# Bias rows added by other engines, norms and transposes in pieces, sums taken from products, and another order of the first transfers, in a one-core graph transformer kernel

## The edit

Seven things are done:

- Bias rows of the first product, of the layers and of q, k and v are no longer products. A transfer repeats each row on all 128 partitions (`rows`); VectorE adds it on the way out of PSUM (ahead of the statistics in the layers), and GpSimd adds the second matrix's row to `nodes` beforehand. The edge bias arrives turned (`bec`) by a transfer of single floats instead of by twelve small products.
- The table for the products that stay is loaded last, after chunk 7, and is split by GpSimd instead of VectorE.
- The first and the last norm, their transposes and copies go in pieces of 1, 2 and 3 tiles instead of two halves.
- ScalarE issues the first third of chunk 0, ahead of the two index vectors; SyncE issues the rest as one transfer.
- In the choice, the rows are centred, and the transposing product has a diagonal of 1/std and 1/std itself as a 129th column, which gives the sums over the rows; it replaces VectorE's reductions.
- In the norm after the experts, the mean of the new rows is worked out from sums that accumulate in passes which run anyway, and one pass of ScalarE; the centred rows are then written before the statistics.
- ScalarE instead of VectorE copies the second half of those transposes, VectorE instead of ScalarE takes q, k and v out, and the transfer of the long vectors (`vecs`) waits for v's copy too.

```diff
-            sp.dma_start(ring[:, 0, 0:CH // 2], chunks[0][:, 0:CH // 2]).then_inc(S("front0_loaded"), 16)
-            sp.dma_start(ring[:, 0, CH // 2:CH], chunks[0][:, CH // 2:CH]).then_inc(S("slot0"), 16)
+            sp.dma_start(ring[:, 0, CH // 3:CH], chunks[0][:, CH // 3:CH]).then_inc(S("slot0"), 16)
             load(1, 1)
             sp.dma_start(edg, edge.rearrange("(p t) k -> p t k", t=ET)).then_inc(S("edge_loaded"), 16)
             sp.dma_start(con[:, K_EPS:N_CST], cst[:, K_EPS:N_CST]).then_inc(S("we_loaded"), 16)
-            sp.dma_start(bsrc[:, 0:D], bias_rows[:, 0:D]).then_inc(S("bias_loaded"), 16)
-            sp.dma_start(selb[:, 0:P], sel[:, 0:P]).then_inc(S("sel0_loaded"), 16)
+            def rows(o, first, n):
+                return sp.dma_start(o, bias_rows[first:first + n, 0:D].rearrange("(a r) v -> a r v", a=1)
+                                    .broadcast_to([P, n, D]))
+            rows(rows1[:, 0:2, :], B_BN, 2).then_inc(S("bn_loaded"), 16)
             sp.dma_start(we, w_edge.rearrange("p (k f) -> p k f", k=2)).then_inc(S("we_loaded"), 16)
-            sp.dma_start(be_s, be_row).then_inc(S("we_loaded"), 16)
+            sp.dma_start(bec[:, :], be_row.rearrange("a (k p) -> p (a k)", p=P), allow_slow_non_contiguous=True
+                         ).then_inc(S("we_loaded"), 16)
             load(2, 2)
-            sp.dma_start(selb[:, P:N_BIAS * P], sel[:, P:N_BIAS * P]).then_inc(S("sel_loaded"), 16)
             load(3, 3)
             sp.dma_start(col[:, :], cols).then_inc(S("cols_loaded"), 16)
             load(4, 4)
-            sp.dma_start(bsrc[:, D:3 * D], bias_rows[:, D:3 * D]).then_inc(S("bias2_loaded"), 16)
-            for c in range(5, SLOTS):
-                load(c, c)
+            load(5, 5)
+            rows(b2_rows[:, 0:1, :], B_B2, 1).then_inc(S("bias_loaded"), 16)
+            load(6, 6)
+            load(7, 7)
+            rows(rows1[:, 2:4, :], B_B1 + 1, 2).then_inc(S("rows_loaded"), 16)
+            rows(b2_rows[:, 1:3, :], B_B2 + 1, 2).then_inc(S("rows_loaded"), 16)
+            sp.dma_start(bsrc, bias_rows).then_inc(S("rows_loaded"), 16)
+            rows(vec[:, 0:3, :], B_QKV, 3).then_inc(S("rows_loaded"), 16)
+            sp.dma_start(selb[:, :], sel).then_inc(S("sel_loaded"), 16)
             with sp.Fori(1, C_FFN // SLOTS) as r:
                 for k in range(SLOTS):
...
                          .rearrange("p (a v) -> p a v", a=6)).then_inc(S("vec_loaded"), 16)
...
-            busy(B[0], 4, selx, 2 * P)
+            pe.wait_ge(S("selx_set"), 4)
+            for i in range(3):
+                pe.wait_ge(S("xn_ready"), i + 1)
+                transposes(piece(xn, i), (B[6], B[7], B[4])[i]).then_inc(S("xn_tr"), 1)
+            busy(B[0], 1, selx, 2 * P)
             pe.wait_ge(S("xnT0_saved"), 1)
-            ring_unit(0, 0, B[2], xnT, start=True, stop=False, ks=FRONT)
+            ring_unit(0, 0, B[2], xnT, start=True, stop=False, ks=range(0, 1))
...
+            for k in (1, 2):
+                ring_unit(0, 0, B[2], xnT, stop=False, ks=range(k, k + 1))
             pe.wait_ge(S("xnT1_saved"), 1)
-            ring_unit(0, 0, B[2], xnT, stop=False, ks=BACK)
-            ring_unit(1, 0, B[3], xnT, start=True, stop=False)
+            ring_unit(0, 0, B[2], xnT, ks=BACK)
+            ring_unit(1, 0, B[3], xnT, start=True)
             pe.wait_ge(S("onehot_ready"), 1)
...
                               start=t == 0, stop=t == ET - 1)
             last.then_inc(S("eat_done"), 1)
-            pe.wait_ge(S("sel0_loaded"), 16)
-            pe.wait_ge(S("btab_ready"), 2)
-            for h in range(2):
...
-            mm(B[5][:, 2 * P:3 * P], halfs, apT[:, :], start=True, stop=True)
+            mm(B[5][:, 2 * P:3 * P], halfs, apT[:, :], start=True, stop=True).then_inc(S("deg_done"), 1)
+            pe.wait_ge(S("b4_free"), 1)
+            pe.wait_ge(S("nodes_ready"), 2)
             for f in range(KT):
-                last = mm(B[5][:, 3 * P + f:3 * P + f + 1], be_s[:, f * P:(f + 1) * P], con[0:1, K_ONE:K_ONE + 1],
-                          start=True, stop=True)
-            last.then_inc(S("deg_done"), 1)
-            pe.wait_ge(S("b4_free"), 1)
-            for f in range(KT):
-                o = B[f // 3][:, f % 3 * P:(f % 3 + 1) * P]
+                o = B[2 + f // 3][:, f % 3 * P:(f % 3 + 1) * P]
...
-            pe.wait_ge(S("sel_loaded"), 16)
             pe.wait_ge(S("deg_saved"), 1)
...
-                    mm(B[h][:, 0:HALF], selb[:, bass.ds((l + B_B1) * P, P)], btab[:, h * HALF:(h + 1) * HALF],
-                       start=True, stop=False)
-                    ring_unit(C_LOOP + h, l + (C_LOOP + h) // SLOTS, B[h], nodT, stop=False)
+                    ring_unit(C_LOOP + h, l + (C_LOOP + h) // SLOTS, B[h], nodT, start=True, stop=False)
...
-                for h in range(2):
-                    mm(B[2 + h][:, 0:HALF], selb[:, bass.ds((l + B_B2) * P, P)],
-                       btab[:, h * HALF:(h + 1) * HALF], start=True, stop=False)
...
-                    ring_unit(c, l + c // SLOTS, B[2], hT, ks=range(k, k + 1))
+                    ring_unit(c, l + c // SLOTS, B[2], hT, start=True, ks=range(k, k + 1))
...
-                bias(bank, B_QKV + i // 2, i % 2)
-                ring_unit(C_QKV + i, (C_QKV + i) // SLOTS, bank, nodT)
+                ring_unit(C_QKV + i, (C_QKV + i) // SLOTS, bank, nodT, start=True)
             pe.wait_ge(S("nodT0_saved"), L_GNN + 1)
-            bias(B[0], B_QKV, 0)
-            ring_unit(C_QKV, C_QKV // SLOTS, B[0], nodT, ks=FRONT)
+            ring_unit(C_QKV, C_QKV // SLOTS, B[0], nodT, start=True, ks=FRONT)
...
-                if ks.start == 0:
-                    bias(B[4 + h], B_QKV + 2, h)
-                ring_unit(c, c // SLOTS, B[4 + h], nodT, ks=ks)
+                ring_unit(c, c // SLOTS, B[4 + h], nodT, ks=ks, start=True)
...
+            pe.wait_ge(S("sel_loaded"), 16)
+            pe.wait_ge(S("btab_ready"), 6)
             pe.wait_ge(S("v0_saved"), 1)
             bias(B[4], B_BO, 0)
...
+                for i in range(3):
+                    f = 3 * h + i
+                    last = mm(bank[:, i * (P + 1):(i + 1) * (P + 1)], nodes[:, f * P:(f + 1) * P], dg,
+                              start=True, stop=True)
+                return last
+            busy(B[0], 7)
+            pe.wait_ge(S("xl_ready"), 2)
+            scaled_turn(0, B[1]).then_inc(S("xl_tr"), 1)
+            pe.wait_ge(S("xl_ready"), 3)
+            scaled_turn(1, B[2]).then_inc(S("xl_tr"), 1)
             busy(B[0], 1)
-            pe.wait_ge(S("xl_ready"), 2)
-            transposes(tiles(nodes, 1), B[2]).then_inc(S("xl_tr"), 1)
-            keep_x(B[6], nodes, 0)
             pe.wait_ge(S("cols_loaded"), 16)
             pe.wait_ge(S("pooled_ready"), 2)
             for k in range(KT):
-                last = mm(B[0][0:1, 0:E_FFN], pooled[:, k:k + 1], col[:, G_RW0 + k * 4:G_RW0 + k * 4 + 4],
+                last = mm(B[5][0:1, 0:E_FFN], pooled[:, k:k + 1], col[:, G_RW0 + k * 4:G_RW0 + k * 4 + 4],
                           start=k == 0, stop=k == KT - 1)
             last.then_inc(S("logit_done"), 1)
-            keep_x(B[7], nodes, 1)
+            for h in range(2):
+                mm(B[6 + h][:, 0:HALF], dg[:, 0:P], nodes[:, h * HALF:(h + 1) * HALF], start=True, stop=False)
             pe.wait_ge(S("xlT_saved"), 2)
             act_s = mix[:, 0, :].rearrange("p (b n) -> p b n", b=2)
             heT = [zh[:, :, :].rearrange("p a (k n) -> p (a k) n", n=P),
...
-            busy(B[2], 22)
+            busy(B[2], 17)
...
-            pe.wait_ge(S("xl3_ready"), 1)
-            transposes(tiles(nodes, 0), B[4]).then_inc(S("xl3_tr"), 1)
-            busy(B[3], 1)
-            pe.wait_ge(S("xl3_ready"), 2)
-            transposes(tiles(nodes, 1), B[6]).then_inc(S("xl3_tr"), 1)
-            busy(B[3], 1)
+            for i in range(3):
+                pe.wait_ge(S("xl3_ready"), i + 1)
+                transposes(piece(nodes, i), (B[4], B[3], B[7])[i]).then_inc(S("xl3_tr"), 1)
...
-            moe_up(B[2], 0, UP_ROW, UP_A, FRONT)
+            moe_up(B[2], 0, UP_ROW, UP_A, range(0, 1))
+            pe.wait_ge(S("xl3T0_saved"), 2)
+            moe_up(B[2], 0, UP_ROW, UP_A, range(1, 3))
...
+            act.dma_start(ring[:, 0, 0:CH // 3], chunks[0][:, 0:CH // 3]).then_inc(S("front0_loaded"), 16)
             act.dma_start(sd_i[:, 1, :], dst.rearrange("(p t) -> p t", t=ET)).then_inc(S("index_loaded"), 16)
             act.dma_start(sd_i[:, 0, :], src.rearrange("(p t) -> p t", t=ET)).then_inc(S("index_loaded"), 16)
             act.wait_ge(S("selx_set"), 1)
             A(gate[0:96, 0:1], selx[:, 0:1], ACT.Sqrt)
             act.wait_ge(S("selx_set"), 2)
             root(1)
-            act.wait_ge(S("xn_tr"), 1)
-            save(flat(xnT, 0), h3(B[6]), "xnT0_saved")
...
             for i in range(2, 8):
+                if i == 6:
+                    act.wait_ge(S("xlb_ready"), 1)
```

(149 more changed lines are left out.)

48 lines of the change are left out of this document (20 added, 28 removed).

## What the kernel has to compute

```python
def reference(x, src, dst, edge_attr, W...):
    xn = ln(x)
    # block 1: message passing, 3 layers, then softmax attention with 8 heads
    nodes = xn @ Wn.T + bn
    edge_proj = edge_attr @ We.T + be
    for l in range(3):
        msgs = nodes[src] + nodes[dst] + edge_proj
        agg = segment_sum(msgs, dst)
        h = concat([nodes, agg]) @ W1[l].T + b1[l]
        h = relu(layernorm(h, ln_g[l], ln_b[l]))
        nodes = h @ W2[l].T + b2[l] + nodes
    q, k, v = split(nodes @ Wqkv.T + bqkv)
    gnn = nodes + softmax(q @ k.T / sqrt(96)) @ v @ Wo.T + bo         # per head
    # block 2: linear attention with 12 heads, q and k through elu + 1
    x = x + gnn + (linear_attention(xn @ w_qkv.T)) @ w_proj.T + b_proj
    # block 3: 2 of 4 experts, chosen from the mean over the rows
    y = ln(x)
    logits = y.mean(axis=0) @ router_w.T + router_b                   # "the choice"
    gate = softmax of the top 2
    out = sum_e gate[e] * (act_e(y @ w1[e] + b1[e]) @ w2[e] + b2[e]) + y
    x = x + layernorm(out, ln_g, ln_b)
    # block 4: two graph attention layers, and a gelu linear attention
    xn = ln(x)
    x = x + gat2(relu(gat1(xn))) + gelu_attention(xn) @ w_proj + b_proj
    # block 5: each row to 1 of 8 experts (hidden size 64)
    return x + moe(ln(x))
```

## Baseline

| what | value |
|---|---|
| time, median of 3 runs | 344.85 us (344.66 to 347.5) |
| time of the profiled execution | 344.28 us, span 342.6 us |
| TensorE (PE) busy | 336.4 us, 98% of the span, filler included |
| VectorE (DVE), ScalarE (ACT), GpSimd (POOL) busy | 139.8, 67.7, 5.6 us |
| granted TensorE clock | 0.999 of full speed, all slices |
| chain that ended last | PE 96%, DVE 2%, DMA 1%, issue 1% |
| moved by DMA | 90.14 MB, mean 263 GB/s |
| DMA busy share, 40 slices of 8.6 us (9 is 90% or more) | 7999999968796878684699899998888034000001 |

### One profiled run, no edit

One profiled execution on the slowest core, in us unless ns is written; L12 is line 12 of the kernel. 1 busy time (PEld: TensorE's weight loads), 2 busy tenths in 40 slices (PEclk: granted clock), 3 DMA queues, 4 the chain that ended last, 5 costly groups with the idle time before them and its releaser, 6 DMA issues.

```text
span 342.6 us, 3963 instructions
## 1 busy us (share of the span) xinstructions
PE 336.4 (98%) x1554; PEld 230.0 (67%) x1554; DVE 139.8 (41%) x267; ACT 67.7 (20%) x129; POOL 5.6 (2%) x16
## 2 busy tenths in 40 slices
PE   8999999999999999999999899999999999999996
PEld 5599556655665565567796469977554556667784
DVE  3645022202220223833513669998605124042522
ACT  2201001100110012221231245342100123215133
POOL 1000000000000001000000200000000000000000
PEclk9999999999999999999999999999999999999999
DMA  7999999968796878684699899998888034000001
GB/s 245 384 350 326 421 427 419 376 222 301 259 324 218 300 267 325 232 310 174 263 373 420 336 429 426 422 416 307 313 314 300 0 115 162 0 0 0 2 0 46
DMA packets 12776, 90.14 MB, mean 263 GB/s; under 512 B 1973, under 2 KB 2613, under 8 KB 4058
## 3 DMA queue, kind: packets, MB, share of 16 engines
q1 hardware_dynamic: 12474, 89.93, 69.3%
q10 hardware_dynamic: 288, 0.02, 0.1%
HBM read 89.55 MB, written 0.39 MB: 263 GB/s over the span
## 4 chain that ended last, share of the span: by engine, by line
PE 96%; DVE 2%; DMA 1%; issue 1%; ACT 0%; DVEq 0%; ACTq 0%
PE B L261 60%; PE B L546 7%; PE B L224 4%; PE B L252 3%; PE B L718 3%; PE B L534 2%; PE B L309 2%; PE B L280 2%; PE B L729 1%; PE B L343 1%; PE B L329 1%; DVE st L988 1%; DMA X<-in_x 1%; PE B L232 1%; PE B L446 1%
## 5 line engine op out<-in xcount | busy, mean ns | idle before, releaser
L261 PE MATMUL B<-ring,nodT 128*128 128x384 f32 x216 | 72.9, 486 | 0.0
L261 PEld LDWEIGHTS B<-ring,nodT 128*128 128x128 f32 x216 | 40.1, 190 | 25.2 <-issue 1.5
L261 PE MATMUL B<-ring,zh 128*128 128x384 f32 x132 | 43.7, 487 | 0.0
L261 PEld LDWEIGHTS B<-ring,zh 128*128 128x128 f32 x132 | 24.8, 190 | 16.2
L261 PE MATMUL B<-ring,xnt 128*128 128x384 f32 x96 | 33.8, 500 | 0.0
L988 DVE BATCH_NORM_STATS2 st<-B 128x6 f32<-128x384 f32 (+1 forms) x10 | 5.1, 512 | 59.6 <-PE B L261 59.1
L261 PEld LDWEIGHTS B<-ring,xnt 128*128 128x128 f32 x96 | 18.6, 198 | 12.3 <-issue 1.2
L546 PE MATMUL B<-nodT,ring 128*128 128x128 f32 x216 | 26.4, 279 | 0.0
L546 PEld LDWEIGHTS B<-nodT,ring 128*128 128x128 f32 x216 | 25.6, 192 | 1.0 <-issue 0.5
L261 PE MATMUL B<-ring,agg 128*128 128x384 f32 x72 | 23.7, 486 | 0.0
L768 ACT ACTIVATE std<-mv,eps 128x1 f32<-128x1 f32 x8 | 2.4, 294 | 92.2 <-DVE mv L995 63.3
(11 more groups left out here) (254 smaller groups left out, 376.4 us busy)
## 6 DMA issues: line engine op xcount, KB each, us to landing
ring<-in_chunks SPq DMA_DIRECT2D x63, 1152.0 KB, 5.5
moe<-in_moe_w SPq DMA_DIRECT2D x1, 3072.0 KB, 26.4
vec<-in_vecs SPq DMA_DIRECT2D x1, 2304.0 KB, 11.3
early<-in_chunks SPq DMA_DIRECT2D x2, 1152.0 KB, 14.7
moe<-in_edge SPq DMA_DIRECT2D x1, 2048.0 KB, 14.1
moe<-in_moe_w SPq DMA_DIRECT2D x1, 1536.0 KB, 19.5
ring<-in_chunks SPq DMA_DIRECT2D x2, 576.0 KB, 5.9
zh<-in_w_edge SPq DMA_DIRECT2D x1, 768.0 KB
```

Source lines behind the costliest of these rows:

```text
L261: last = mm(bank[:, 0:HALF], lhsT[:, k, :], chunk[:, k * HALF:(k + 1) * HALF], start=start and k == 0, stop=stop and k == KT - 1)
```

## Measured

New time over old: 0.9896, so faster.

| | before | changed |
|---|---|---|
| time, median | 344.75 us (344.25 to 347.5) | 341.26 us (340.6 to 341.58) |
| ratio of the times, 95% interval | | 0.9896 [0.9859, 0.9934] |
| profiled span | 342.6 us | 339.4 us |
| TensorE / VectorE / ScalarE / GpSimd busy | 336.4 / 139.8 / 67.7 / 5.6 us | 331.7 / 134.1 / 68.0 / 26.3 us |
| moved by DMA | 90.14 MB | 94.07 MB |

A forecast was written before the change was run, and what follows sets the result against it. TensorE was taken to bound the kernel nearly everywhere (busy 98% of the span, 96% of the chain). From 344.85 us, gains of 6.6 and losses of 0.3 and 1.5 gave 340.0 us, range 337.4 to 343.4.

The forecast's parts named there:

- the start: Before the first unit: shorter pieces and the earlier third of chunk 0 replace most of 0.85 us of filler, gaining 0.7 us.
- the choice: In the choice: two small copies replace reductions of 1.13 us, less the making of the diagonal, gaining 0.5 us.
- the norm behind the experts: Behind the experts: the statistics (1.01 us) leave the chain and small operations join it, gaining 0.9 us.
- 1.8 us set aside for losses in the layers: In the layers: 0.3 us for VectorE's additions ahead of the norm, 1.5 us for GpSimd's split and the transfers.
- 3.3 + 1.0 us: On TensorE's chain: twenty bias products removed gain 3.3 us; twelve edge bias products removed, less a copy wait, gain 1.0.
- The transfers in layer 0: Transfers saturated until about 68 us get some 4 MB more ahead of chunk 8; 1.5 us lost, shared with GpSimd's split.
- GpSimd against VectorE: Layer 0: GpSimd's table subtractions, 5.4 us each, may hold up VectorE's 0.36 us maximum; 1.5 us lost, shared with transfers.
- The adds ahead of the norm: Each layer: VectorE adds 0.56 us, partly returned as the norm's 1.26 us reads SBUF; about 0.1 us lost per layer.
- The last norm: At the last norm: a gain of 0.2 us.

## Review

### Why the prediction was right on the whole, and where its steps missed

It forecast 340.0 us with a range of 337.4 to 343.4; 341.26 us was measured, against 344.75 before. The direction, the main mechanism and the order of size were right. Several terms were off, most of all the start, which had the wrong sign. That the sum still came near is partly luck: the start, the choice and the norm behind the experts together gave 3.0 us less than forecast, and of the 1.8 us set aside for losses in the layers only 0.44 was used. The terms of the chains add up to the 3.2 us of the spans.

**The main cause: matrix instructions left a queue that is the chain.** TensorE is busy for 98% of the span, and 96% of the chain that ended last was its work. The eighteen bias products of the layers and of q, k and v that went (0.16 to 0.17 us each, about 3.0 us together) brought 2.33 us between the first transposes of layer 0 and 167 us, with 0.44 lost on the way. In the front the two bias products and the 1.42 us of edge bias products went, and the stretch from the end of the edge sums to the edge projection shrank from 1.97 to 0.47 us. With the bias part alone the kernel took 342.21 us against 344.65, ratio 0.9947 [0.9918, 0.9977], so this part makes it faster by itself, by 2.4 of the 3.5 us. The prediction had 3.3 + 1.0 us for it; 3.8 were measured in the chain (1.5 and 2.3), with the 0.44 us of loss already taken off.

**The start: 0.7 us were forecast as gained, 1.3 were lost.** The prediction let shorter pieces and an earlier first third of chunk 0 replace filler, and put what that third does to x at nothing; that is the step that failed. The third was issued in the same microsecond as x, and x landed by 5.28 us; with the third issued by SyncE behind x, and nothing else changed, it landed by 3.9 and the first products began at 7.08 us instead of 8.77. With the third on ScalarE but behind the index vectors, x was early too (3.15 us) and the third late (TensorE started at 9.38 us). So for x the moment decides, not the queue, which fits transfers of both queues sharing one capacity. The pieces themselves did what was forecast: with x on time the first products began at 7.08 us, against 8.07 in the kernel before. The Trainium skill, page "DMA: Bandwidth & Descriptors", section "Issuing engines are not separate DMA queues", says that transfers started by different engines run on the same 16 DMA engines and interleave, and that a second issuing engine saves only sequencer time. By that rule, the traces agree: the statistics of x's first half began at 4.48 us beside the early third and at 3.15 to 3.3 without it.

Only 0.70 of the 1.3 us are the later start. The other 0.56 us are the pace of the first two units, a term that the sum did not have: its products came every 0.64 us until about 12.4 us instead of 10.6, and only then every 0.32 us. Before them TensorE had stood still for 1.17 us, against 0.17. With the third on SyncE behind x, the filler ran without a gap and the first products went at the quick pace from 7.08 us on. That the standing still delayed the quick pace is read from these traces and was not tested by itself: in the kernel before, with a gap of only 0.17 us, the quick pace came at 10.6 us and not at 7.

**The transfers in layer 0: named, mispriced, and worth more than they cost here.** The prediction put 4 MB more ahead of chunk 8, which "lands just as it is needed", and 1.5 us on that and on GpSimd together. In the changed kernel TensorE does not wait for chunk 8, as it comes there only 0.5 us earlier than before. But the chunk is a floor: with x on time, TensorE reached layer 0's transposes 2.4 us sooner, waited 1.85 us for chunk 8, and the kernel took 342.1 us, no less than the changed one (its executions at full clock 0.6 us less). With 2.4 MB of the new transfers moved behind chunk 15 as well, it took 338.25 us (ratio 0.982 [0.9787, 0.9852]). So the loss at the start and the added transfers hide each other: mending the start alone (ratio 0.992) or moving the transfers alone (0.9871) made no difference clear of the noise, mending both 2.6 us by the ratios (0.9896 to 0.982 of about 344.5 us).

**A long wait costs more than itself.** In the kernel with the bias part alone, one execution stood 3.31 us for chunk 8, and the twelve products behind it took 6.90 us instead of 4.14, at a granted clock of 0.58 on average from 60 to 65 us. With the third of chunk 0 issued late, a wait of 2.08 us at the start was followed by a granted clock of 0.50 from 11 to 13 us, and all seven executions had a mean clock below 0.999. The prediction had no such term. The changed kernel was spared: its trace has no such wait in layer 0, and its four executions were at 0.999 or 1.0.

**GpSimd against VectorE: right mechanism, small price.** The prediction feared that the split of the bias table holds up VectorE's maximum, and put the subtraction at 5.4 us. It was the conversion of the table to bfloat16 (2.10 us) that met it: the maximum took 0.76 us instead of 0.36, and TensorE waited. The layer's part behind its last transposes took 12.05 us, where 11.61 would have been its products alone: 0.44 us. The subtraction took 4.54 us, less than the estimate, and started just behind. With the split moved later the maximum took 0.36 us again, which shows the cause. The Trainium skill, page "SBUF — State Buffer", section "SBUF: two separate sides", has VectorE, in its two-port modes or with two inputs in SBUF, and GpSimd share one port pair under an exclusive lock, held for a whole instruction. By that rule, the trace agrees: the maximum began at 54.36, the conversion ended at 54.90, and 0.22 us remained; VectorE's three passes just before, which read PSUM, took 1.05 us beside the conversion as they did without it.

**The adds ahead of the norm cost nothing.** 0.1 us a layer was forecast. The norm's passes fell from 1.26 to 0.87 us, since they now read SBUF, and in layers 1 and 2 the gain is 0.63 us a layer, close to the four bias products of each.

**The choice: 0.5 us forecast, 0.15 measured** (from the end of the attention's products to the first logit product, 3.64 to 3.49 us). VectorE's reductions of 1.13 us did go, but the step that failed is a term put at nothing: the prediction took off the making of the diagonal alone, as if the transposing product cost what a transpose costs. As a float32 product with a scaled diagonal it is two instructions for each tile, twelve in 1.61 us, where the six transposes were 0.94 us. The one-element subtraction stood still for 1.43 us behind GpSimd's addition, as before.

**The norm behind the experts: 0.9 forecast, 0.27 measured.** The statistics left the chain, but two small operations joined it (0.23 us each), the accumulating passes grew from 0.57 to 0.64 us, and above all the halves now come one behind the other: the first half's transposes are 0.9 us earlier by the same count, the second half's start 0.98 us behind them, and both stand ahead of the unit in TensorE's queue. The last norm was sized right (0.2 forecast, 0.21 measured).

What stays open: how much of the difference between the medians 341.26 and 340.0 us, with the 2.4 MB moved behind chunk 15 but ScalarE's early third kept, is more than the 0.3 us of the two spans. The choice and the norms were not run by themselves; their figures are differences between two traces.

### What to carry to other kernels

Where one engine's queue is the chain, short instructions taken out of it are gained nearly in full, if the engines that take them over have slack. When several parts of a change act in a row, ask for each gain which wait becomes the next floor: here an early start and 4 MB of new transfers cancelled each other, and only both mended together gave 2.6 us. Price what else a new instruction form costs (here a product in a transpose's place, 0.67 us), not only what it saves. A transfer issued at the same moment as the one that the first instruction needs is paid for by that instruction, even when another engine issues it; 0.9 us later it cost x nothing.

### What the runs showed of the hardware that was not expected

- After TensorE had stood still for 3.31 us in the middle of the kernel, its next products ran at about half speed (6.90 us for twelve, against 4.14), with a granted clock of 0.58 from 60 to 65 us, between the levels of 2.4 and 1.2 GHz. Executions of that program fell into two groups, 341.0 to 342.3 us and 344.6 to 346.3 us. With the third of chunk 0 issued late, a wait of 2.08 us near the start was followed by a granted clock of 0.50 from 11 to 13 us. With it issued by SyncE behind x, a wait of 1.85 us in layer 0 was followed by products at full pace (4.14 us for twelve). With x early and chunk 8 on time, the four executions were all at a clock of 0.999 or 1.0.
- A transpose of 128 x 128 floats is one instruction of 0.11 us on the chain, a float32 product of the same size two such: 0.66 us for six tiles against 1.34 us (the six products of the neighbour sums, in twelve instructions).
- One VectorE pass that accumulates a sum beside its result took 0.64 us on the chain instead of about 0.57, the read of the accumulator included.
